# Bias operands of two products laid out over all rows of the contraction

### Which function is being tuned?

```python
# gnn, over 40000 edges (src, dst)
agg = segment_sum(xn[src], dst) / maximum(cnt, 1)[:, None]
h = xn @ w_self.T + agg @ w_neigh.T + bias
x = x + relu(layernorm(h) * gamma + beta) + linear_attention(xn)
# feed-forward on y = layernorm(x) * ln_scale + ln_bias
out_shared = swiglu(y @ shared_in_w.T) @ shared_out_w.T + shared_out_b
# cnt: 1 for the two experts that a row is routed to; comb: their weights
routed = cnt @ expert_out_bias
for e in range(8):
    routed += comb[:, e:e+1] * (swiglu(y @ expert_in_w.T) @ expert_out_weight[e].T)
x = x + out_shared + routed
```

### What was edited?

`rows16` grows from 2 to 128 rows and is cleared by GpSimd before VectorE writes its two rows; the ones operand, which has 128 rows already, is read in full. The counts and the table of the last product lie in `etabs`, a buffer of 125 rows; its first 881 single-precision columns are cleared once the aggregation is normalised, and the product reads 125 rows of it in place of 18. The added rows hold zero on the bias side of the gnn's product, and on both sides of the last. A semaphore, `b_zero`, orders the two clearings before the writes.

```diff
--- before.py
+++ after.py
@@ -151,7 +151,7 @@
         kvbd = sb("kvbd", [128, PAIRS, HD + 1])
         gcat = sb("gcat", [P, 4 * DIM])
         gam, bet = gcat[:, 0:DIM], gcat[:, DIM:2 * DIM]
-        rows16 = sb("rows16", [2, DIM], F16)
+        rows16 = sb("rows16", [128, DIM], F16)
         bproj = sb("bproj", [P, DIM])
         kph = [bproj[:, :]] + [mscr[0:P, DIM * z:DIM * (z + 1)] for z in range(KPH - 1)]
         ones16 = sb("ones16", [128, 128], F16)
@@ -191,6 +191,9 @@
         cntT = etabs[0:18, :].bitcast(F16)[:, 0:NODES]
 
         ob16 = etabs[0:18, NODES // 2:NODES // 2 + DIM // 2].bitcast(F16)
+        bias_rows_f = etabs[:, 0:NODES // 2 + DIM // 2]
+        cntT_all = etabs[:, :].bitcast(F16)[:, 0:NODES]
+        ob16_all = etabs[:, NODES // 2:NODES // 2 + DIM // 2].bitcast(F16)
         half16 = big[:, nacc:nacc + nagg]
         ring = [W[0:P, 4 + g, :, :].rearrange("p s n -> p (s n)") for g in range(2)]
         ring += [gcat[:, :].bitcast(F16), half16[0:P, 5400:5400 + CH * (KEYS + 128)]]
@@ -219,7 +222,7 @@
         tok_of = nc.dram_tensor("tok_of", (NG * ST, 1), I32).ap()
 
 
-        names = ("ld_edges", "ld_x0", "ld_x1", "ld_x2", "ld_wk", "ld_wq", "ld_small", "ld_bd", "ld_bp", "bp_add",
+        names = ("ld_edges", "ld_x0", "ld_x1", "ld_x2", "ld_wk", "ld_wq", "ld_small", "ld_bd", "ld_bp", "bp_add", "b_zero",
                  "pool_const", "pool_bd", "pool_ch", "dve_ch", "act_ch",
                  "iota_rdy", "rng_T", "rng_S", "first_rdy", "vi_dg", "vi_bc", "vi_red", "vi_row", "ex_row", "ex_col", "ex_pre", "ex_sum", "tab_rdy",
                  "id_rdy", "sq_req", "sq_done", "xn_rdy", "xT_mm", "xT_h", "xT_rdy",
@@ -356,6 +359,10 @@
             pool.wait_ge(S["xn_rdy"], TILES)
             for t in range(TILES):
                 rows_low(t)
+
+            g.memset(rows16[:, :], 0.0).then_inc(S["b_zero"], 1)
+            pool.wait_ge(S["an_rdy"], NBLK)
+            g.memset(bias_rows_f, 0.0).then_inc(S["b_zero"], 1)
 
             pool.wait_ge(S["ld_bp"], 16)
             pool.wait_ge(S["q_rdy"], 3 * PAIRS)
@@ -1088,16 +1095,19 @@
 
             def bias_rows():
                 dve.wait_ge(S["ld_small"], 16 * 8)
-                link(v.tensor_scalar(rows16[:, :], rows, WS, None, ALU.mult))
-                link(v.scalar_tensor_tensor(out=rows, in0=rows, scalar=WS, in1=rows16[:, :], op0=ALU.mult, op1=ALU.subtract))
+                dve.wait_ge(S["b_zero"], 1)
+                two = rows16[0:2, :]
+                link(v.tensor_scalar(two, rows, WS, None, ALU.mult))
+                link(v.scalar_tensor_tensor(out=rows, in0=rows, scalar=WS, in1=two, op0=ALU.mult, op1=ALU.subtract))
                 link(v.tensor_scalar(rows, rows, ident[0:2, 1:2], None, ALU.mult))
-                v.scalar_tensor_tensor(out=rows16[:, :], in0=rows16[:, :], scalar=ident[0:2, 0:1], in1=rows, op0=ALU.mult, op1=ALU.add).then_inc(S["b_rdy"], 1)
+                v.scalar_tensor_tensor(out=two, in0=two, scalar=ident[0:2, 0:1], in1=rows, op0=ALU.mult, op1=ALU.add).then_inc(S["b_rdy"], 1)
 
             def late_constants():
                 link(v.tensor_scalar(gws[:, :, 0], gw[:, :, :], WS, None, ALU.mult))
                 v.scalar_tensor_tensor(out=gws[:, :, 1], in0=gw[:, :, :], scalar=WS, in1=gws[:, :, 0], op0=ALU.mult,
                                        op1=ALU.subtract).then_inc(S["gws_rdy"], 1)
                 dve.wait_ge(S["tab_rdy"], 1)
+                dve.wait_ge(S["b_zero"], 2)
                 link(v.tensor_scalar(lowm[:, :], tri[0:18, 9:10], -1.0, 1.0, ALU.mult, ALU.add))
                 link(v.tensor_scalar(ob16, ob[:, :], WS, None, ALU.mult))
                 link(v.scalar_tensor_tensor(out=ob[:, :], in0=ob[:, :], scalar=WS, in1=ob16, op0=ALU.mult, op1=ALU.subtract))
@@ -1360,7 +1370,7 @@
                 return ins
 
             def add_bias(dst):
-                te.matmul(dst, ones16[0:2, 0:P], rows16[:, :], start=True, stop=False)
+                te.matmul(dst, ones16[:, 0:P], rows16[:, :], start=True, stop=False)
 
             def unitv(u):
                 return lambda s, c: W[:, (u + c // 4) % NSLOT, s, (c % 4) * 512:(c % 4) * 512 + 512]
@@ -1758,7 +1768,7 @@
                 if t >= 8:
                     pe.wait_ge(S["so_add"], t - 7)
                 d = sobank[t % 8][0:P, :]
-                te.matmul(d, cntT[:, t * P:(t + 1) * P], ob16, start=True, stop=False)
+                te.matmul(d, cntT_all[:, t * P:(t + 1) * P], ob16_all, start=True, stop=False)
                 split3(d, lambda s, c: hT[:, s, c, t * P:(t + 1) * P], unitv(U_SOUT), J, False, True).then_inc(S["so_mm"], 1)
```

### What does the profiler show before the change?

The page is one execution under the profiler, slowest core; times in us unless marked ns, Lnnn a source line. Parts: engine busy times, 40 slices in busy tenths (PEclk is TensorE's granted clock), DMA queues, the critical chain, the costliest instruction groups (busy, mean ns, idle before and its releaser), DMA issues.

```text
span 723.8 us, 12090 instructions
## 1 busy us (share of the span) xinstructions
PE 702.0 (97%) x4382; PEld 434.3 (60%) x4382; DVE 386.8 (53%) x735; ACT 262.1 (36%) x386; POOL 172.3 (24%) x170
## 2 busy tenths in 40 slices
PE   6979999999999999999999999999899999999998
PEld 6646677775676556665766544447655555555554
DVE  5886678966577577865345512222336532531164
ACT  3853233325732322365344223333435352622000
POOL 4250000000070000023223257732222112212462
PEclk9999999999999999999999999999999999999999
DMA  9200003000121330012234212231176847744674
GB/s 247 107 1 1 1 2 117 2 8 8 63 84 60 110 123 1 0 30 58 88 115 125 84 23 59 60 118 59 59 247 212 314 170 246 247 131 140 204 210 150
DMA packets 24416, 73.90 MB, mean 102 GB/s; under 512 B 7058, under 2 KB 7404, under 8 KB 20273
## 3 DMA queue, kind: packets, MB, share of 16 engines
q1 hardware_dynamic: 8607, 39.74, 16.2%
q0 software_dynamic: 10768, 25.52, 12.1%
q10 hardware_dynamic: 4994, 8.01, 3.0%
HBM read 57.90 MB, written 15.31 MB: 101 GB/s over the span
## 4 chain that ended last, share of the span: by engine, by line
PE 86%; DVE 7%; ACT 3%; issue 2%; DMA 1%; POOL 0%; SPq 0%; DVEq 0%; POOLq 0%
PE banks L1356 66%; PE banks L1405 7%; PE banks L1716 4%; PE banks L1393 3%; PE banks L1587 1%; PE banks L1379 1%; DVE st L771 1%; DMA x<-in_x 1%; PE banks L1596 1%; PE banks L1420 1%; ACT big L616 1%; PE banks L1386 1%; PE banks L1559 1%; DVE x L1137 1%; PE banks L1761 0%
## 5 line engine op out<-in xcount | busy, mean ns | idle before, releaser
L1356 PE MATMUL banks<-W,xT 128*125 128x512 f16 (+1 forms) x1392 | 315.1, 381 | 4.4 <-ACT big L472 2.0
L1356 PEld LDWEIGHTS banks<-W,xT 128*125 128x125 f16 (+2 forms) x1392 | 165.4, 121 | 128.0 <-issue 8.0
L1356 PE MATMUL banks<-xT,W 128*128 128x500 f16 (+1 forms) x720 | 128.1, 339 | 0.4 <-DVE xn L1163 0.4
L1356 PEld LDWEIGHTS banks<-xT,W 128*128 128x128 f16 x720 | 69.9, 97 | 56.5 <-issue 0.7
L748 DVE SCALAR_TENSOR_TENSOR W<-stg,W 128x2048 f16<-128x2048 f32 x30 | 68.5, 2304 | 47.6 <-ACT W L438 47.6
L1356 PE MATMUL banks<-W,big 128*125 128x512 f16 x360 | 81.5, 381 | 0.0
L1356 PEld LDWEIGHTS banks<-W,big 128*125 128x125 f16 x360 | 48.4, 137 | 29.2 <-issue 2.3
L369 POOL TENSOR_TENSOR big<-xn,big 125x512 f16<-125x512 f32 x20 | 23.5, 1173 | 170.4 <-ACT big L631 170.4
L380 POOL DMA_INDIRECT xn<-h_rows,tokidx x29 | 34.1, 1175 | 124.5 <-PE banks L1716 108.6
L1326 DVE CAST xT<-banks 128x1024 f32 x22 | 26.9, 1223 | 61.0 <-PE banks L1716 61.0
L438 ACT ACTIVATE W<-stg 128x2048 f16<-128x2048 f32 x30 | 56.3, 1902 | 0.0
(11 more groups left out here) (324 smaller groups left out, 786.9 us busy)
## 6 DMA issues: line engine op xcount, KB each, us to landing
stg<-in_units SPq DMA_DIRECT2D x30, 1024.0 KB, 5.2
y_rows<-xT ACTq DMA_DIRECT2D x29, 256.0 KB, 5.5
h_rows<-big POOLq DMA_DIRECT2D x10, 500.0 KB, 3.6
out_x<-x SPq DMA_DIRECT2D x10, 224.0 KB
stg<-in_wqkT SPq DMA_DIRECT2D x2, 1024.0 KB, 11.1
x<-in_x SPq DMA_DIRECT2D x2, 896.0 KB
xn<-h_rows,tokidx POOLq DMA_INDIRECT x29, 5.6
x<-in_x SPq DMA_DIRECT2D x1, 448.0 KB
```

The source lines that it names most:

```text
L1356: ins = te.matmul(dst, lhs(sl, c), rhs(sr, c), start=(first and c == 0 and k == 0), stop=(last and c == n - 1 and k == 2))
```

### How long did it take before?

| | before |
|---|---|
| time, median of 3 (lowest to highest) | 724.67 us (723.69 to 727.03) |
| the profiled execution, its span | 723.8 us |
| TensorE busy | 702.0 us (97%), 4382 products |
| VectorE busy | 386.8 us (53%) |
| ScalarE busy | 262.1 us (36%) |
| GpSimd busy | 172.3 us (24%) |
| TensorE's share of the chain that ended last | 86% |
| granted TensorE clock | 9 tenths or more in each of 40 slices |

### What happened to the run time?

The edit hardly moved the run time (-0.32%).

| | before | after |
|---|---|---|
| time, median of 20 runs (lowest to highest) | 726.09 us (723.05 to 730.27) | 724.16 us (720.23 to 727.28) |
| ratio after to before, 95% interval | | 0.9968 (0.9952 to 0.9983) |
| profiled execution, its span | 723.8 us | 721.1 us |
| mean granted TensorE clock in it | 1.000 | 0.991 |
| TensorE busy | 702.0 us | 697.7 us |

The change is faster by 0.32%, 2.3 us (1.2 to 3.5), where 4.6 us was forecast; the medians alone lie 1.9 us apart.

What follows compares the result with a forecast made beforehand. TensorE was taken to bound both changed stages. From 724.7 us, 2.3 us for the gnn and 2.3 us for the last stage came off, giving 720.1 us, 8 times in 10 between 718.6 and 722.8 us.

Steps and rivals of the forecast that it cites:

- TensorE's saving: Gnn and last stage: with all rows filled, 25 products take 5.40 us a tile, not 5.67; 5.6 us for both stages.
- The gnn's share: Gnn: nine biases lie ahead of the chain's exit to VectorE, 2.5 us, of which 2.3 us were counted.
- The last stage's share: Kernel's end: of 2.8 us at most 2.4 arrive, VectorE's idle time being 2.37 us; the rest becomes waiting for gathers.
- The base: Whole kernel: the time before the change, 724.7 us, from which the forecast gains were subtracted.
- The way to no gain: Both stages: separate load belongs to operand or accumulation-group switch, pace stays; 725.2 us if a clearing hinders VectorE; within 0.5%: 0.22.
- The clearings: Two clearings on GpSimd, where it has nothing to do and the rows are needed much later: they add nothing.

Runs made afterwards that it cites:

- second comparison: The changed kernel once more against the kernel before, both on one other chip with granted clocks kept: 721.93 us against 727.31 us, ratio 0.9931 (0.9901 to 0.9960).

### Why the prediction missed

**TensorE's saving: right.** The prediction took 0.28 us off each of 20 tiles by giving the bias product the pace of its neighbours. Measured: 5.40 us a tile after, 5.68 us before, in both stages. The cause is the height of the operand: with 64 rows the tile stayed at 5.68 us, with 96 rows it took 5.40. So a lone product of 2, 18 or 64 rows among products of 128 costs 0.28 us more than one of 96, 125 or 128. Why the height counts in this way is not shown.

**The gnn's share: right, a little low.** It was put at 2.3 us, for VectorE's small waits. The stretch from the gnn's start to the update behind its second group shrank from 63.95 to 61.40 us, 2.55 us, and as much with the gnn's product changed alone: VectorE's waits took nothing of it.

**The last stage's share: the step that was mis-sized.** The prediction has "So the last stage gives at most 2.4 us", and counts 2.3 of them. That took the 2.37 us by which one profiled execution had VectorE idle ahead of the last product as a fixed cushion. It is not: with the last stage left slow and only the gnn changed it was 1.16 us. In the four traces with the fast last stage (the change twice, the last product changed alone, and the one with 96 rows in it) VectorE was through with the last gathered rows 1.50, 1.88, 0.58 and 0.31 us after the product was ready, so that of 2.8 us saved 1.3, 0.9, 2.2 and 2.5 arrived, 1.7 in the mean of these four executions. Where the second expert's rows were neither gathered nor added, VectorE waited 4.05 us for the last product of the changed kernel, and the change was worth 4.8 us (721.23 against 726.07 us). Against the 4.3 us with all gathers (below) that difference is within the scatter of the runs; it is the traces that show the loss at the end.

**The base: the other term that was off.** The predicted time was counted from 724.67 us, the median of three runs; over 20 runs the kernel before took 726.09 us. The range allowed for the size of the gain, and not for the base.

**What is left open.** 2.55 and 1.7 us make 4.2 us. One line through 30 runs of the changed kernel and 49 of the kernel before that have a granted clock, with 4.7 us for each 0.01 of it, says 4.3 us (3.5 to 5.1), where 4.6 was forecast. The main cause of the measured outcome is thus the saving on TensorE, 5.3 us by the traces, less about 1 us that turns into a wait for gathered rows. The measured 724.16 us lie 4.1 us over the forecast: 1.4 are the base, 0.6 the last stage, less 0.2 for the gnn, and the remaining 2.3 belong to no step of the prediction. They are what the first comparison has less than 4.2 us by its medians (1.9). By intervals it gave 1.2 to 3.5 us, and a second comparison 2.9 to 7.2 us, with 721.93 us for the changed kernel. The first one's 20 runs of before had a mean of 726.3 us where the 49 others had 727.6; whether their clock, their chip or chance made them fast is not shown, since no clock was kept for them. That the forecast gain of 4.6 us lies as near as it does to the line's 4.3 is in part luck: the gnn's share was put 0.2 us too low and the last stage's 0.6 us too high.

**The way to no gain.** That the separate load might come from the change of operand or accumulation group and not from the row count was wrong: with 96 rows the last product has the operands and the accumulation group that it had with 18, and its load runs ahead (0.8 us of idle time for ten loads, against 3.9).

**The clearings: right.** 0.52 and 0.84 us on GpSimd in idle time; nothing waited for them.

### What carries over to other kernels?

Where one product of few rows (2, 18 and 64 were measured) stands among products of 128 rows, pad its operands with zero rows: it cost one clearing for each stage here (0.52 and 0.84 us on an idle GpSimd), and each such place was worth 0.28 us while TensorE set the pace. Before counting a gain at the kernel's end, find what comes second there and how far behind it is in more than one execution: 2.8 us on TensorE were worth 0.9 to 2.5 us, by when the gathers came. One trace shows such a margin once: here it was 2.37 us in one and 1.16 us in another. And where single runs spread over 7 us, a gain of 4 us wants its base, its comparison and the granted clock from many runs.

### What was not expected of the hardware?

The granted clock fell in some executions at the same place and not in others: after 0.6 to 0.8 us of idle TensorE between 195 and 200 us, most of it one wait of 0.67 us for VectorE, it was 0.50 from 200 to 205 us in the trace of the change and in that with the gnn's product changed alone, 0.67 when the change ran again, and 1.00 in the other five: the kernel before, the last product changed alone, 64 and 96 rows, and both kernels with half the gathers. With it at 0.50 the gnn began at 237.7 us, with it at 0.67 at 236.4 us, with it at 1.00 at 233.8 to 234.5 us. Up to there the kernels differ by the two clearings alone, and three of the five without a fall have these too. What made it fall in three of the eight and not in the others is not shown.

A weight load of 96 rows took 136 ns and ran under the product before it: one starts at 673.22 us, its own product at 673.43, with the products ahead busy to 673.60 us. One of 64 rows took 129 ns and did not: it starts together with its own product, both at 245.43 us, after 0.39 us in which no load ran. The shorter load was the dearer one.
